# Attention with an expert layer on one core: queries, keys and V kept on chip, scores in row tiles of 32

**Trace summary.** One profiled execution on the slowest core, in us unless ns is written; L12 is line 12 of the kernel. 1 busy time (PEld: TensorE's weight loads), 2 busy tenths in 40 slices (PEclk: granted clock), 3 DMA queues, 4 the chain that ended last, 5 costly groups with the idle time before them and its releaser, 6 DMA issues.

```text
span 903.9 us, 14421 instructions
## 1 busy us (share of the span) xinstructions
PE 765.8 (85%) x4932; PEld 328.4 (36%) x4932; DVE 494.1 (55%) x1315; ACT 584.6 (65%) x684; POOL 150.5 (17%) x152
## 2 busy tenths in 40 slices
PE   1623998999749999799998999899998989999961
PEld 0310331222124445354453455444444444431211
DVE  7683266176215664456654565455663776527537
ACT  1312778877626786468765687566975767789850
POOL 7000006776000000000000000000000000057770
PEclk9955999999969999899998999989999989999985
DMA  3024302223412223221232223322234220132320
GB/s 105 26 74 184 158 29 75 93 90 105 155 63 78 80 97 115 100 97 55 96 120 104 81 86 99 119 80 73 86 107 131 96 70 11 51 94 77 97 76 23
DMA packets 39366, 80.31 MB, mean 89 GB/s; under 512 B 5152, under 2 KB 27680, under 8 KB 37024
## 3 DMA queue, kind: packets, MB, share of 16 engines
q1 hardware_dynamic: 35232, 71.42, 22.9%
q0 software_dynamic: 4096, 8.40, 3.1%
HBM read 54.63 MB, written 25.17 MB: 88 GB/s over the span
## 4 chain that ended last, share of the span: by engine, by line
PE 57%; DMA 15%; DVE 11%; POOL 7%; ACT 4%; issue 4%; SPq 3%; POOLq 0%; DVEq 0%
PE ps L1211 17%; PE ps L1228 16%; DMA vst<-v_aug 10%; PE ps L1276 10%; PE ps L1243 5%; PE ps L1148 4%; POOL v_all L453 3%; POOL xn_all L453 3%; ACT ex L522 3%; PE ps L1172 3%; DMA qk_parts<-partT 3%; SPq L331 2%; DVE xn_all L612 1%; PE ps L1178 1%; DMA qk_parts<-ex 1%
## 5 line engine op out<-in xcount | busy, mean ns | idle before, releaser
L522 ACT ACTIVATE ex<-ps 128x1024 f32<-128x1024 f32 x512 | 496.5, 1022 | 207.4 <-PE ps L1228 205.9
L1228 PE MATMUL ps<-qst,kst 128*128 128x512 bf16 x1024 | 279.4, 390 | 63.8 <-DMA vst<-v_aug 60.5
L1211 PE MATMUL ps<-ex,vst 128*9 128x512 f32 x2048 | 272.8, 605 | 4.3 <-DVE osb L1012 4.0
L1228 PEld LDWEIGHTS ps<-qst,kst 128*128 128x128 bf16 x1024 | 87.3, 100 | 208.9 <-ACT ex L522 88.7
L453 POOL DMA_INDIRECT xn_all<-expert_out,slot x32 | 31.7, 989 | 586.1 <-DMA expert_out<-ys_s 576.7
L1276 PE MATMUL ps<-xs_hi,w_hi 128*128 128x256 f32 (+1 forms) x234 | 77.0, 329 | 5.8 <-DVE xs_hi L1055 3.8
L1276 PEld LDWEIGHTS ps<-xs_hi,w_hi 128*128 128x128 f32 (+1 forms) x234 | 42.0, 180 | 106.9 <-issue 82.8
L1012 DVE COPY osb<-ps 128x512 f32<-128x512 f32 x32 | 22.1, 691 | 97.3 <-PE ps L1211 97.3
L1211 PEld LDWEIGHTS ps<-ex,vst 128*9 128x9 f32 x2048 | 30.4, 88 | 116.6 <-issue 107.0
L444 POOL DMA_INDIRECT expert_in<-xn_all,slot x64 | 64.1, 1001 | 42.1 <-DVE slot L832 22.9
L518 ACT ACTIVATE th<-ps 128x256 f32<-128x256 f32 (+1 forms) x117 | 44.9, 383 | 40.1 <-PE ps L1276 40.1
(11 more groups left out here) (185 smaller groups left out, 635.0 us busy)
## 6 DMA issues: line engine op xcount, KB each, us to landing
w_ex<-wpack SPq DMA_DIRECT2D x39, 544.0 KB, 3.3
kst<-qk_parts SPq DMA_DIRECT2D x16, 576.0 KB
qst<-qk_parts SPq DMA_DIRECT2D x48, 192.0 KB
qk_parts<-partT SPq DMA_DIRECT2D x42, 128.0 KB
xs_s<-expert_in SPq DMA_DIRECT2D x39, 128.0 KB, 3.4
expert_out<-ys_s SPq DMA_DIRECT2D x39, 128.0 KB, 1.7
expert_in<-w_ex SPq DMA_DIRECT2D x9, 512.0 KB, 7.5
v_aug<-vbuf SPq DMA_DIRECT2D x8, 288.0 KB, 2.5
```

Of the source, the lines that this page charges most:

```text
L522: A(ex[:, st % 2, 2 * hp:2 * hp + 2, :], ps[:, 2 * hp:2 * hp + 2, :], ACT.Exp, scale=DH ** -0.5, bias=SHIFT).then_inc(s["exp_done"], 1)
L1211: last = M(bank(O_BANK)[32 * h:32 * h + VA, :], vst[par][:, kb, h * VA:(h + 1) * VA], ex[:, st % 2, h, :], start=(kb == 0), stop=(kb == JT ...
L1228: last = M(ps[:, h, :], kst[par][:, h, kb * P:(kb + 1) * P], qst[par][:, h, qh * QH:(qh + 1) * QH], start=True, stop=True)
```

**Starting point.**

| | before |
|---|---|
| median of 3 runs | 906.43 us |
| lowest, highest | 906.17, 908.23 us |
| span of the profiled execution (its own time is not among the three) | 903.9 us |
| TensorE busy | 765.8 us (85%), 4932 instructions |
| ScalarE busy | 584.6 us (65%), of it exponentials 496.5 us in 512 instructions of 970 ns busy |
| VectorE busy | 494.1 us (55%) |
| GpSimd busy | 150.5 us (17%) |
| TensorE busy in 480 to 560 us (expert tiles) | 79.73 of 80 us, ScalarE 59.21 us |
| TensorE busy in 120 to 180 us (no expert tiles) | 56.00 of 60 us, ScalarE 49.43 us |
| TensorE busy in 0 to 60 and 60 to 120 us | 21.22 and 36.63 of 60 us |
| the three bfloat16 parts' transposes | 16.8 us of TensorE, 192 instructions |
| last exponentials | near 870 us |

**Computes.**

```python
xn = _layernorm(x)
v = _log_map(mu, xn)                              # one factor a token
def proj_h(w):                                    # (B, T, 16, 8)
    sp = clip(w[..., 1:], -5, 5)
    x0 = sqrt(1 + sum(sp ** 2) + EPS)             # component 0 of a head is replaced
    return concatenate([x0, sp])
q, k = proj_h(v @ Wq.T), proj_h(v @ Wk.T)
vv = heads(v @ Wv.T)
sc = (-q[..., 0] * k[..., 0] + q[..., 1:] . k[..., 1:]) / sqrt(8)
out = softmax(sc) @ vv
attn = _project(_exp_map(mu, merge(out) @ Wo.T))
logits = xn @ w_router.T; probs = softmax(logits); topw, topi = top_k(probs, 2)
ffn = sum over the two experts of topw * (silu(xn @ gate.T) * (xn @ up.T)) @ down.T
result = x + attn + ffn
```

**Patch.** Nothing of queries, keys and V goes to DRAM. After projection, queries and keys are turned as float32 and split into two fp32r parts (`qkT`, 128 features x 1024 tokens). For each group and each of queries and keys, two matmuls with a matrix of zeros and ones (`pick`) select 32 rows a head, which pair the parts, and VectorE copies the result to `qst` or `kst` (128 partitions: four heads x 32 rows). A score matmul contracts 32 partitions of its own head. V is written to `vaug` in place. The scores' two pairs of a step are no longer issued together: gate and up products, and some uses of the lent banks, come between them. All 256 steps are unrolled; the expert tiles start at step 64 and come every 3.6 steps; `TB` is 3 instead of 4. Until step 60 three PSUM banks are lent in turn, after it one. GpSimd normalises batches 1 to 3. Square roots after the first half batch leave ScalarE for VectorE, the first excepted and the last of the end. The epilogue of a batch runs within the next batch.

```diff
-SROWS = NPART * NPART * DH
-TB = 4
+TB = 3
-X_AT = (0, 3, 7, 11, 14, 18, 22, 26)
-Y_AT = (5, 8, 12, 16, 20, 23, 27, 31)
+FFN0 = 64
+X_AT = [FFN0 + (k * 18) // 5 for k in range(FT)]
+Y_AT = [x + 5 for x in X_AT]
+STACK_AT = {(1, 0): 4, (0, 0): 6, (1, 1): 12, (0, 1): 14}
+LENT_BANKS = [(5, 6, 7)[i % 3] if u[0] < FFN0 - 4 else 7 for i, u in enumerate(USES)]
...
-        qst = [sb(f"qst{k}", [KROWS, HG, S], BF16) for k in range(2)]
-        kst = [sb(f"kst{k}", [KROWS, HG, S], BF16) for k in range(2)]
-        vst = [sb(f"vst{k}", [P, JT, HG * VA]) for k in range(2)]
+        qkT = sb("qkT", [P, 2, 2, 2, S], F32R)
+        vaug = sb("vaug", [P, 2, JT, H * VA])
+        qst = [sb(f"qst{k}", [P, S], F32R) for k in range(2)]
+        kst = [sb(f"kst{k}", [P, S], F32R) for k in range(2)]
...
# TensorE
+                elif kind == "qkT":
+                    hb, w = args
+                    pe.wait_ge(s["timed"], 2 * hb + (1 if w else 2))
+                    last = transposes(dst, qk[hb % 2][:, :, w * D:(w + 1) * D], HJ)
+                elif kind == "st":
+                    n, w, half = args
+                    b, grp = n // GB, n % GB
+                    pe.wait_ge(s["lent_read"], PLACE["qkT", (2 * b + half, w)] + 1)
+                    rows = slice(32 * grp, 32 * (grp + 1))
+                    for t in range(2):
+                        last = M(dst, pick[rows, 2 * w + t], qkT[rows, b % 2, w, t, half * QH:(half + 1) * QH],
+                                 start=(t == 0), stop=(t == 1))
...
+            def scores(st, hp):
+                n, qh, kb = st // GSTEPS, st // JT % 2, st % JT
+                if st:
+                    pe.wait_ge(s["exp_done"], 2 * st + hp - 1)
+                for h in (2 * hp, 2 * hp + 1):
+                    rows = slice(32 * h, 32 * (h + 1))
+                    last = M(ps[:, h, :], kst[n % 2][rows, kb * P:(kb + 1) * P],
+                             qst[n % 2][rows, qh * QH:(qh + 1) * QH], start=True, stop=True)
+                last.then_inc(s["scores_ready"], 1)
...
-                for st in range(STEPS):
-                    scores(st)
-                    if st:
-                        weigh(it, st - 1)
-                    if st in sg.gu:
-                        gate_up(sg.gu[st])
-                    for use in sg.at[st]:
-                        lent_bank(use)
+            for st in range(NSTEP):
+                scores(st, 0)
+                if st in GU_AT:
+                    gate_up(GU_AT[st])
+                for i in USES_AT.get((st, MID), ()):
+                    write(i)
+                scores(st, 1)
+                if st:
+                    weigh(st - 1)
+                for i in USES_AT.get((st, LATE), ()):
+                    write(i)
...
# VectorE, emptying a lent bank
+                elif kind == "qkT":
+                    V.tensor_copy(hi, src).then_inc(s["hi_ready"], 1)
+                    V.tensor_tensor(lo, src, hi.bitcast(F32), ALU.subtract).then_inc(s["lent_read"], 1)
+                elif kind == "st":
+                    V.tensor_copy((qst, kst)[w][n % 2][:, half * QH:(half + 1) * QH], src
+                                  ).then_inc(s["lent_read"], 1)
```

More of the change, by code:

```diff
@@ L127 @@
[L127 to L149, removed]
+K_SINH = 11
@@ L152, in factorial @@
+USES = psum_uses()
+PLACE = {(u[2], u[3]): i for i, u in enumerate(USES)}
+USES_AT = {}
+for i, u in enumerate(USES):
+    USES_AT.setdefault(u[:2], []).append(i)
+LENT_BANKS = [(5, 6, 7)[i % 3] if u[0] < FFN0 - 4 else 7 for i, u in enumerate(USES)]
+BANK_FREE = [1 + max([v for v in range(i) if LENT_BANKS[v] == LENT_BANKS[i]], default=-1) for i in range(len(USES))]
 def factorial(n):
@@ L396, in _, with load_tile @@
-            run(sp, iteration)
+            def load_tile(f):
+                e = sp.value_load(tile_expert[0:1, f:f + 1], min_val=0, max_val=E - 1)
+                sp.dma_start(w_ex[f % TB][:], wpack[e]).then_inc(tile_loaded[f % TB], 16)
+                sp.dma_start(xs_s[f % TB][:], xs_rows[f]).then_inc(tile_loaded[f % TB], 16)
+            sp.wait_ge(s["experts_ready"], 1)
+            sp.wait_ge(s["scattered"], 16 * TOP * NT)
+            for f in range(TB):
+                load_tile(f)
@@ L397, in _ @@
+            for f in range(FT):
+                sp.wait_ge(s["lent_read"], PLACE["y", (f,)] + 1)
+                sp.dma_start(ys_rows[f], ys_s[f % YB][:]).then_inc(y_stored[f % YB], 16)
+                if f + TB < FT:
+                    load_tile(f + TB)
             for b in range(B):
@@ L424, in _, with squares, normalise @@
                    allow_small_or_imprecise_dtypes=True).then_inc(c, 1)
[L425 to L430 removed]
+            g.memset(pick[:].bitcast(F32), 0.0).then_inc(c, 1)
+            one_cols = vaug[:].rearrange("p a j (h c) -> p (a j h) c", c=VA)[:, :, DH:VA]
+            g.memset(one_cols, 1.0).then_inc(s["vones"], 1)
+            g.memset(zeros, 0.0).then_inc(s["zeros_set"], 1)
+            def squares(hb):
+                pool.wait_ge(s["qk_clipped"], hb + 1)
+                g.tensor_tensor(sq[hb % 2][:], qk[hb % 2][:], qk[hb % 2][:], ALU.mult).then_inc(s["qksq_ready"], 1)
+            squares(1)
+            def normalise(b):
+                for t in range(b * JT, (b + 1) * JT):
+                    last = g.tensor_scalar(tiles(xn_all[:])[:, t], tiles(x_all[:])[:, t],
+                                           col["rstd"][:].rearrange("p b j -> p (b j)")[:, t:t + 1], nmr[:, t:t + 1],
+                                           ALU.mult, ALU.add)
+                last.then_inc(s["xn_ready"], 1)
+                pool.wait_ge(s["xn_ready"], b + 1)
+                g.tensor_scalar(v_all[:, b], xn_all[:, b], 8.0, -8.0, ALU.min, ALU.max).then_inc(s["clipped"], 1)
+            pool.wait_ge(s["nmr_ready"], 1)
+            for b in range(1, B):
+                normalise(b)
             for b in range(1, B):
@@ L440, in _ @@
             pool.wait_ge(s["zero_filled"], 16 * NZERO)
-            rows = xn_all[:].rearrange("p b j d -> p (b j) d")
+            rows = tiles(xn_all[:])
             for t in range(NT):
@@ L445, in _ @@
                                          rows[:, t, :], None).then_inc(s["scattered"], 16)
+            for hb in range(4, NHB):
+                squares(hb)
             for k in range(YB):
-                pool.wait_ge(y_stored[k], 16 + 16 * len(range(k, FT, YB)))
+                pool.wait_ge(y_stored[k], 16 * len(range(k, FT, YB)))
             pool.wait_ge(s["scattered"], 16 * TOP * NT)
+            pool.wait_ge(s["lent_read"], PLACE["vT", (NHB - 1,)] + 1)
             for t in range(NT):
                 for k, dst in ((0, xn_all), (1, v_all)):
-                    g.indirect_dma_start(dst[:].rearrange("p b j d -> p (b j) d")[:, t, :], None, ys_d,
+                    g.indirect_dma_start(tiles(dst[:])[:, t, :], None, ys_d,
                                          bass.IndirectOffsetOnAxis(ap=slot[k][:, t:t + 1], axis=0)
@@ new lines, in _ @@
+            for st in range(NSTEP):
+                exponents(st, 0)
+                if st in GU_AT:
+                    n = GU_AT[st]
+                    m = IC[n % 3][1]
+                    act.wait_ge(s["gu_psum"], n + 1)
+                    A(th[0:m, n % 2, :], bank(GU_BANK + n % 2)[0:m, 0:ST], ACT.Tanh, scale=0.5
+                      ).then_inc(s["tanh_done"], 1)
+                exponents(st, 1)
+                if st == 21:
+                    act.wait_ge(s["chain_dve"], 13 + 8)
+                    A(number("ln", JT, NT), number("a", JT, NT), ACT.Ln).then_inc(s["ln_ready"], 1)
+                if st == 24:
+                    act.wait_ge(s["mask_ready"], 2)
+                    A(tiny["em"][:], tiny["dm"][:], ACT.Exp).then_inc(s["exp_dm"], 1)
@@ L559, in _, with root @@
             V = nc.vector
-            tiles = lambda v: v.rearrange("p b j d -> p (b j) d")
             number = lambda n: col[n][:].rearrange("p b j -> p (b j)")
             root_steps = [0]
-            def root(out, x, tmp, plus=0.0):
-                n = x.shape[1]
-                xs, y, r = (tmp[:, i * n:(i + 1) * n] for i in range(3))
+            def root(dst, src, plus=0.0):
+                n = src.shape[1]
+                xs, y, t = (rtmp[:, i * P:i * P + n] for i in range(3))
                 def step(ins):
@@ new lines, in sums, with roots, times @@
+            def sums(hb):
+                dve.wait_ge(s["qksq_ready"], hb + 1)
+                V.tensor_reduce(qss[hb % 2][:], sq[hb % 2][:].rearrange("p j (n c) -> p (j n) c", c=DH)[:, :, 1:],
+                                AX.X, ALU.add).then_inc(s["qkss_ready"], 1)
+            def roots(hb):
+                dve.wait_ge(s["qkss_ready"], hb + 1)
+                root(qss[hb % 2][:], qss[hb % 2][:], 1.0 + EPS).then_inc(s["q0_ready"], 1)
+            def times(hb):
+                dve.wait_ge(s["q0_ready"], hb + 1)
+                t = qss[hb % 2][:].rearrange("p (j w h) -> p j w h", w=2, h=H)
```

(221 more changed lines are left out.)

955 lines of the change are left out of this document (290 added, 665 removed).

**After the run.** Slower: a run takes 7.3% more time than it did.

| | before | after |
|---|---|---|
| median | 906.51 us (4 runs, 906.17 to 908.23) | 973.82 us (4 runs, 969.83 to 975.1) |
| ratio to before | | 1.0727 (95% interval 1.0704 to 1.0751) |
| span of the profiled execution | 903.9 us | 967.7 us |

A forecast was written before the change was run, and what follows sets the result against it. TensorE bounds the kernel where expert tiles run; elsewhere it is about even with ScalarE. Terms: 906 - 32 - 64 - 40 + 16 + 15 - 8 = 793, set to 785 us for better packing, range 745 to 830.

The forecast's parts named there:

- Bound of the kernel: Expert-tile steps: TensorE bounds them, busy 79.73 of 80 us; elsewhere a step is about even between TensorE and ScalarE.
- Start 32 us earlier, first scores near 51 us: Kernel start: with root, turning, split and selection on chip, first scores come near 51 instead of 82.8 us.
- The later waits for stacks from DRAM, 64 us, would go: After the start: TensorE's remaining waits for stacks returning from DRAM, about 64 us, vanish entirely.
- Scores, 40 us saved: Score matmuls: row-tiled fp32r pairs overlap, 0.76 instead of 0.96 us a step; 40 of 51 us counted.
- Selection, +16 us: TensorE: 128 added selecting matmuls cost 33 us with fills, less 16.8 us of bfloat16 transposes.
- VectorE's other work and the bank, 15 us: Waits in the single lent bank's fixed order and late normalised rows from GpSimd add 15 us; VectorE's copies mostly hidden.
- End, 8 us better: End and in between: earlier epilogues and missing table loads give 5 to 10 us, 8 in the sum.
- The rival that I named: Scores: 32-row matmuls run serially, 1.96 us a step, adding 307 us, near 1,092; chance of slower by over 0.3%: 0.05.

**Why the prediction was wrong.**

Forecast were 785 us and, at worst by my range, 830; measured 973.8. The direction was wrong. The main cause: in the stretch with expert tiles (steps 64 to 208 of 256) TensorE had hardly any time to spare, and the change put new work and new waits there. With the new selection of rows left out for 14 of 16 groups the kernel took 904.4 us (-69), with the four scores of a step issued together (and the tanh moved with them) 927.5 us (-46), with VectorE's square roots and epilogues in that stretch left out 932.9 us (-41), and with all three edits 829.2 us, 8.8% faster than before. These three costs, 145 us together, outweigh all that keeping the data on chip gained. The 829 us are no time for the whole work: that kernel leaves out the selection, which the changed kernel needs, and epilogues that the kernel before had too.

- **Bound of the kernel.** The prediction had TensorE as the bound of the expert steps. This was right before the change (79.73 of 80 us busy). After it TensorE is busy 537 of 599 us there and waits for VectorE for nearly all of the rest.
- **Start 32 us earlier, first scores near 51 us.** The first scores came at 35.0 us, and the first exponential 48 us earlier than before. But this was handed back at once: steps 0 to 24 took 103.3 instead of 59.7 us. The projections of the second half batch used to be done before the first scores and now lie among these steps, and 65.8 of the 103.3 us ran at the 1.2 GHz clock (granted clock 0.68), against 3.7 us before. Step 24 is reached 4.5 us earlier, not 32. The step that failed is to take an earlier first step for an earlier end. Which of the additions slows these steps was not tried. The trace shows the clock, 7.2 us of new selecting matmuls, and otherwise TensorE work that the kernel before also had done by step 24.
- **The later waits for stacks from DRAM, 64 us, would go.** Mis-sized by two. The 92.5 us in 8 waits from which it came count TensorE's weight loads as well as its matmuls. For the matmuls alone the same line of the kernel before has

```profile
  DMA vst<-v_aug: 60.5, 6
```

  of which 28.3 us is the start, so 32.2 us was to be had later on. The gain of steps 24 to 64, 18.4 us, is in keeping with it: 16.2 us of that wait lay there.
- **Scores, 40 us saved.** The saving in size was near, and the reason it wasn't more was missed. Busy time of scores fell by 36 us. The forecast had 0.38 us for a pair of heads and 0.76 us a step; a pair held TensorE for 0.42 to 0.43 us, 0.85 us a step. fp32r in row tiles of 32 does run heads side by side: four heads issued together also held TensorE for 0.43 us at best. The tiling page of the Trainium skill ("TensorEngine Tiling (Array Packing)", Key Properties) says the tiles work independently and that a change of tiling mode drains the engine; the trace agrees with the first. It also shows a cost that does not grow from two heads to four, but no run shows how much of that is a drain. The prediction took the cut into two pairs as given; undoing it, with the tanh's move, was worth 46 us.
- **Selection, +16 us.** This term failed worst. I priced only TensorE's matmuls, 33 us, against the bfloat16 transposes that go, 16.8 us. Leaving the selection out took off 69 us. About 36 us were TensorE's part, near my 33; the other 33 us are VectorE's copies of 512 columns, 0.69 us each. They were taken as hidden "beneath TensorE" for the most part. They were not: after step 60 a single bank is lent, the program gives TensorE one fixed order, and its next use of the bank waits for the copy. With the copies cut to one column 33 us went. Whether more lent banks would hide them was not tried.
- **VectorE's other work and the bank, 15 us.** Too small. Leaving out the square roots and the epilogues gave 41 us. VectorE is 54% busy, but it too works in one order, and its chains stand in front of gate products and copies for which TensorE waits. One dependent chain of 12 instructions took 3.6 us; in the stretch of about 8 us around it, in which VectorE alone carried the chain of waits, TensorE stood still for 3.0 us. Before the change ScalarE took these square roots in this stretch, and the epilogue of the first two batches began only at step 192.
- **The clock.** Not in the sum. In steps 64 to 208 the changed kernel had 81.9 us at 1.2 GHz against 34.7 before; with all three edits it was 3.4 us. At that level a pair of score matmuls took 0.72 us instead of 0.43, and a product with V 1.82 instead of 0.97, so by these an estimated 32 to 37 us of the 145 us are the clock. Why it falls so often stays open. Idle time of TensorE alone does not account for it: with all three edits TensorE was idle 47.0 of 474.8 us, nearly the same share as the 61.8 of 599.0 us of the changed kernel; with the scores issued together it was idle 90 of 560 us, and had 54.1 us at the low clock.
- **End, 8 us better.** The time after the last exponential fell by 3.3 us. The steps without expert tiles run at 2.11 us, with TensorE and ScalarE both busy for over 90% of the time, as forecast.

The rival that I named, row tiles that run one after another, did not happen.

**What to carry to other kernels.**

Price a new step on every engine that its buffer passes through: where one PSUM bank (the memory that matmuls write to) was lent in a fixed order, the copy that emptied it cost about as much as the matmuls that filled it, though the copying engine was busy only 54% of the time. A row-tiled group took about as long with two heads as with four, so keep it whole and put other work around it, not into it. Work moved out of the start must land where an engine has room, or it is only done later; and waits listed for weight loads and for matmuls of one line are not to be added.

**What the runs showed of the hardware.**

- Four fp32r score matmuls of 32 rows and 512 columns held TensorE for 0.43 us until the next work (0.67 us or more in a quarter of the steps), and two of them 0.42 to 0.43 us. "TensorE: Matmul & The Clock Gate" of the Trainium skill (Part 3, Measured speedup vs the span model) gives 3.07 times for four row tiles of this size. By the trace four bfloat16 matmuls over all rows took 0.96 us, so the gain here was 2.2 times with the fills on both sides, less than the page's figure; the two are not the same comparison.
- A VectorE copy from PSUM to an fp32r tile took 0.69 us for 512 columns and 0.15 to 0.16 us for one.
- The half clock does not follow TensorE's idle time alone. In steps 64 to 208 the changed kernel was idle 61.8 of 599.0 us and had 81.9 us at the low level; with VectorE's chains left out no wait of TensorE was longer than about 1.5 us, and 41.0 us were still at the low level; with all three edits it was idle 47.0 of 474.8 us and had 3.4 us there.
